# Attention: the softmax division moved to the output, value parts packed into one operand, and a new order of projections and transpositions on two banks

**Profiler page.** One profiled execution on the slowest core, in us unless ns is written; L12 is line 12 of the kernel. 1 busy time (PEld: TensorE's weight loads), 2 busy tenths in 40 slices (PEclk: granted clock), 3 DMA queues, 4 the chain that ended last, 5 costly groups with the idle time before them and its releaser, 6 DMA issues. The chain is left out here.

```text
span 4380.7 us, 84722 instructions
## 1 busy us (share of the span) xinstructions
PE 4015.9 (92%) x26560; PEld 3515.2 (80%) x26560; DVE 3132.5 (72%) x7202; ACT 2575.3 (59%) x7152; POOL 2197.3 (50%) x2335
## 2 busy tenths in 40 slices
PE   5999999999999987999999999999959999999998
PEld 4888888888888875888888888888848888888887
DVE  5888888888888886788778778778844444444444
ACT  4777777777777763444444444444436666666665
POOL 5556555565555632455455555545534444444443
PEclk9999999999999998999999999999969999999999
DMA  3443344333443333444454454454431111111111
GB/s 106 102 97 86 86 99 107 96 86 86 101 109 92 86 82 121 110 118 103 109 123 103 107 125 103 102 128 104 100 107 32 36 41 36 43 36 36 41 36 39
DMA packets 156248, 379.27 MB, mean 87 GB/s; under 512 B 32212, under 2 KB 36948, under 8 KB 154388
## 3 DMA queue, kind: packets, MB, share of 16 engines
q1 hardware_dynamic: 156196, 378.62, 34.2%
HBM read 126.84 MB, written 50.86 MB: 41 GB/s over the span
## 5 line engine op out<-in xcount | busy, mean ns | idle before, releaser
L1625 DVE TENSOR_TENSOR e_diff<-e_recon_bank,e_xT 128x512 f32<-128x512 f32 x512 | 333.1, 689 | 598.7 <-PE e_recon_bank L47 580.8
L966 ACT ACTIVATE r_sT_hi<-r_scores 128x384 fp32r<-128x384 f32 x512 | 251.7, 492 | 687.3 <-DVE r_scores L1077 687.3
L1577 ACT ACTIVATE e_diff<-e_diff,e_dcol 128x256 f32<-128x256 f32 x1024 | 510.5, 501 | 220.8 <-DVE e_diff L1625 220.8
L373 ACT ACTIVATE a_prob<-a_scores,a_nmax 128x256 f32<-128x256 f32 x512 | 242.4, 473 | 289.1 <-DVE a_nmax L435 289.0
L442 DVE TENSOR_SCALAR a_prob<-a_prob,a_rden 128x256 f32<-128x256 f32 (+1 forms) x1024 | 394.7, 427 | 18.1
L45 PE MATMUL a_proj<-a_w_hi,a_xt_hi 128*128 128x512 f32 x768 | 322.0, 419 | 74.9 <-DVE a_w_lo L524 33.0
L1077 DVE TENSOR_TENSOR r_scores<-r_scores,r_mtab 128x256 f32<-128x256 f32 x512 | 218.5, 427 | 236.1 <-PE r_scores L1236 235.9
L307 POOL TENSOR_TENSOR a_rstd<-a_var,a_power 128x16 f32<-128x16 f32 x128 | 373.1, 2915 | 10.0
L1540 POOL TENSOR_TENSOR e_h_hi<-e_h,e_ones 128x256 fp32r<-128x256 f32 x256 | 159.2, 622 | 419.9 <-ACT e_h L1570 419.9
L45 PE MATMUL e_recon_bank<-e_h_hi,e_dec_hi 128*128 128x256 f32 x1024 | 295.6, 289 | 33.9 <-POOL e_h_lo L1542 33.8
L45 PE MATMUL a_out<-a_pT_hi,a_v_hi 128*128 128x256 f32 (+1 forms) x1024 | 290.8, 284 | 29.8 <-DVE a_oT_lo L452 17.7
(11 more groups left out here) (219 smaller groups left out, 14587.7 us busy)
## 6 DMA issues: line engine op xcount, KB each, us to landing
a_stack<-a_qkT_hi SPq DMA_DIRECT2D x512, 128.0 KB, 2.5
r_stack<-r_qkT_hi SPq DMA_DIRECT2D x512, 128.0 KB, 2.6
r_xbuf<-x SPq DMA_DIRECT2D x65, 512.0 KB, 7.7
a_stack<-a_qkT_lo SPq DMA_DIRECT2D x256, 128.0 KB, 2.5
r_stack<-r_qkT_lo SPq DMA_DIRECT2D x256, 128.0 KB, 2.4
a_xt_raw<-xT SPq DMA_DIRECT2D x33, 512.0 KB, 6.1
r_ct_raw<-ctxT SPq DMA_DIRECT2D x33, 512.0 KB, 6.9
a_xtok<-x SPq DMA_DIRECT2D x32, 512.0 KB, 7.4
```

What stands on the lines that cost most here:

```text
L373: act.activation(prob[:, slot, 0:2 * P], SB[slot % 2][:, 0:2 * P], ACT.Exp, bias=nmax[:, slot, 1:2], accum_out=den[:, slot, 1:2])
L966: act.activation(sT_hi[:, k], SB[k][:, 0:3 * P], ACT.Copy).then_inc(s_shi, 1)
L1577: last = act.activation(diff[:, k, c * T:(c + 1) * T], diff[:, k, c * T:(c + 1) * T], ACT.Square, bias=dcol[:, at:at + 1], accum_out=sq[:, ...
L1625: dve.tensor_tensor(diff[:, k], RB[k][:], xT[:, par, 2 * k:2 * k + 2].rearrange("p c t -> p (c t)"), ALU.subtract).then_inc(s_diff, 1)
```

**Starting point.**

| what | value |
|---|---|
| time, median of 3 | 4381.09 us |
| the profiled execution, its own time | 4382.45 us |
| span of the profiled execution | 4380.7 us |
| PE busy | 4015.9 us (92%) |
| DVE busy | 3132.5 us (72%) |
| ACT busy | 2575.3 us (59%) |
| POOL busy | 2197.3 us (50%) |
| mean granted TensorE clock | 0.982 of full speed |

**Reference program.**

```python
k = _ln((x @ Wk.T).reshape(b, t, h, s), kln_w, kln_b)
q = _ln((x @ Wq.T).reshape(b, t, h, s), qln_w, qln_b)
v = (x @ Wv.T).reshape(b, t, h, s)
dot = einsum('bqhs,bkhs->bhqk', q, k) / sqrt(s)
dot = where(causal, -inf, dot)
attn = softmax(dot, axis=-1)
out = einsum('bhqk,bkhs->bqhs', attn, v).reshape(b, t, e)
x = _layernorm(x + out @ Wu.T)
```

**Patch.** The probabilities are no longer divided before they are turned. The sums of each row are kept for all heads, inverted once for each sequence, widened to 128 x 1024, turned by eight TensorE transpositions, and multiplied onto the transposed output. High and low values of a head lie side by side in one stationary operand of 65 columns, so that a product with the probabilities has four matmuls where it had six; the low rows come out beside the high rows and are added by VectorE. The projections of queries and keys all use one bank, each two slots after the one before; the transpositions use the other. The rounding copy of queries and keys moves from ScalarE to VectorE, and the low parts of the output move to GpSimd.

```diff
-        OUT_SLOTS = {7: 0, 9: 1, 11: 2, 13: 3, 15: 4, 1: 5, 3: 6, 5: 7}
-        QK_SLOTS, QK_BANK = (0, 2, 4, 6), (0, 1, 0, 1)
-        U_SLOTS, U_BANK = (8, 10), 1
-        TURN_SLOTS, TURN_BANK = (6, 8, 9, 11), 0
-        V_SLOTS, V_BANK = (12, 14), (1, 0)
+        OUT_SLOTS = {6: 0, 8: 1, 10: 2, 12: 3, 14: 4, 0: 5, 2: 6, 4: 7}
+        SUM_SLOTS = {7: 0, 9: 1, 11: 2, 13: 3, 15: 4, 1: 5, 3: 6, 5: 7}
+        QK_SLOTS = (0, 2, 4, 6)
+        R_SLOTS, R_BANK = (3, 5), 1
+        TURN_SLOTS, TURN_BANK = (7, 8, 10, 11), 1
+        U_SLOTS, U_BANK = (10, 12), 0
+        V_SLOTS, V_BANK = (8, 14), (0, 1)
...
-            def divide(g, slot):
-                dve.wait_ge(s_exp, g + 1)
-                dve.reciprocal(rden[:, slot], den[:, slot]).then_inc(s_rden, 1)
-                dve.wait_ge(s_rden, g + 1)
-                for t, cs in ((1, slice(0, 2 * P)), (0, slice(2 * P, 3 * P))):
-                    last = dve.tensor_scalar(prob[:, slot, cs], prob[:, slot, cs], rden[:, slot, t:t + 1], None, ALU.mult)
-                last.then_inc(s_pn, 1)
+            def reciprocals(hj, par):
+                dve.wait_ge(s_exp, 16 * (2 * hj + par + 1))
+                dve.reciprocal(rden[:], den[:, par]).then_inc(s_rden, 1)
+
+            def widen(hj, par):
+                dve.wait_ge(s_rden, 2 * hj + par + 1)
+                dve.wait_ge(s_store[par], 16 * (hj + 1))
+                dve.tensor_copy(x1_sb[:, par].rearrange("p t (h s) -> p t h s", h=HEADS),
+                                rden[:].unsqueeze(3).broadcast_to([P, TT, HEADS, S])).then_inc(s_wide, 1)
...
-            def out_lo(hj, par, p):
-                dve.wait_ge(s_ohi, 8 * (2 * hj + par) + p + 1)
-                (place, src), (high, _) = of_pair(oT_lo, par, p), of_pair(oT_hi, par, p)
-                dve.tensor_tensor(place, src, high.bitcast(F32), ALU.subtract).then_inc(s_olo, 1)
+            def out_sum(hj, par, p):
+                dve.wait_ge(s_low, 8 * (2 * hj + par) + p + 1)
+                rows, c = slice(S * (p // 2), S * (p // 2) + S), 2 * (p % 2)
+                dve.tensor_tensor(out[rows, par, c:c + 2].rearrange("p c t -> p (c t)"), OB[p % 2][0:S, :], low[:, p % 2],
+                                  ALU.add).then_inc(s_sum, 1)
+
+            def normalise(hj, par, k):
+                dve.wait_ge(s_rT, 2 * (2 * hj + par) + k + 1)
+                dve.wait_ge(s_sum, 8 * (2 * hj + par) + 7 + k)
+                cs = out[:, par, 2 * k:2 * k + 2].rearrange("p c t -> p (c t)")
+                dve.tensor_tensor(cs, PB[R_BANK][:], cs, ALU.mult).then_inc(s_on, 1)
+
+            def out_hi(hj, par, k):
+                dve.wait_ge(s_on, 2 * (2 * hj + par) + k + 1)
+                cs = slice(2 * k, 2 * k + 2)
+                dve.tensor_copy(oT_hi[:, cs], out[:, par, cs]).then_inc(s_ohi, 1)
...
             def values(g, par, s, k):
 
-                c, out = s % C, OB[s // 2 % 2][:, s % 2 * T:s % 2 * T + T]
-                fs = slice(c * P, (c + 1) * P)
+                rows = OB[s // 2 % 2][0:2 * S + 1, s % 2 * T:s % 2 * T + T]
+                first, second = (v_pack[:, par, 2 * S * (HEADS * t + head_of(s)):2 * S * (HEADS * t + head_of(s)) + 2 * S + 1]
+                                 for t in range(TT))
                 pe.wait_ge(s_plo, g + 1)
-                split_product(pe, out, [(v_hi[:, par, 0, fs], v_lo[:, par, 0, fs])],
-                              [(pT_hi[:, k, 0:T], pT_lo[:, k, 0:T])], stop=False)
-                last = split_product(pe, out[:, P:T], [(v_hi[:, par, 1, fs], v_lo[:, par, 1, fs])],
-                                     [(pT_hi[:, k, T:T + P], pT_lo[:, k, T:T + P])], start=False)
+                pe.matmul(rows, first, pT_hi[:, k, 0:T], start=True, stop=False, skip_group_check=True)
+                pe.matmul(rows, first, pT_lo[:, k, 0:T], start=False, stop=False, skip_group_check=True)
+                pe.matmul(rows[:, P:T], second, pT_hi[:, k, T:T + P], start=False, stop=False, skip_group_check=True)
+                last = pe.matmul(rows[:, P:T], second, pT_lo[:, k, T:T + P], start=False, stop=True, skip_group_check=True)
...
+            def turn_rden(hj, par, k):
+
+                pe.wait_ge(s_wide, 2 * hj + par + 1)
+                for c in (2 * k, 2 * k + 1):
+                    for t in range(TT):
+                        at = (c % 2) * T + t * P
+                        last = pe.transpose(PB[R_BANK][:, at:at + P], x1_sb[:, par, t, c * P:(c + 1) * P], idf[:])
+                last.then_inc(s_rT, 1)
...
                     if proj and s in QK_SLOTS:
                         g = QK_SLOTS.index(s)
-                        if g < 2:
-                            pe.wait_ge(s_vlo, 2 * n)
+                        if g:
+                            pe.wait_ge(s_var, 4 * n + g)
                         else:
-                            pe.wait_ge(s_var, 4 * n + g - 1)
+                            pe.wait_ge(s_vlo, 2 * i + 1)
+                            if prev:
+                                pe.wait_ge(s_res, 2 * i - 2)
                         project(*nxt, g)
```

More of the change, by code:

```diff
@@ L100, in self_attention @@
         stack = sb("stack", [3 * S, 2, HC, C, T], F32R)
-        v_hi = sb("v_hi", [P, 2, TT, D], F32R)
-        v_lo = sb("v_lo", [P, 2, TT, D], F32R)
+        low = sb("low", [S, 2, 2 * T])
+        v_pack = sb("v_pack", [P, 2, TT * HEADS * 2 * S + 2], F32R)
+        v_parts = [v_pack[:, par, 0:TT * HEADS * 2 * S].rearrange("p (t h s) -> p t h s", t=TT, h=HEADS) for par in range(2)]
         nmax = sb("nmax", [P, 4, 2])
-        den = sb("den", [P, 4, 2])
-        rden = sb("rden", [P, 4, 2])
+        den = sb("den", [P, 2, TT, HEADS])
+        rden = sb("rden", [P, TT, HEADS])
         prob = sb("prob", [P, 4, 3 * P])
@@ L108, in self_attention @@
         pT_lo = sb("pT_lo", [P, 2, 3 * P], F32R)
-        oT_hi = sb("oT_hi", [P, 2, C, T], F32R)
-        oT_lo = sb("oT_lo", [P, 2, C, T], F32R)
+        out = sb("out", [P, 2, C, T])
+        oT_hi = sb("oT_hi", [P, C, T], F32R)
+        oT_lo = sb("oT_lo", [P, C, T], F32R)
         stats = sb("stats", [P, 2, 6])
@@ L164, in self_attention @@
         s_o = sem("out_pair")
+        s_low = sem("low_rows")
+        s_sum = sem("out_summed")
+        s_wide = sem("rden_widened")
+        s_rT = sem("rden_turned")
+        s_on = sem("out_normalised")
         s_ohi = sem("out_hi")
@@ L191, in heads, with head_of @@
             return ap[:].rearrange("p (h s) -> p h s", h=HEADS)
-        def of_pair(oT, par, p):
-            rows, c = slice(S * (p // 2), S * (p // 2) + S), 2 * (p % 2)
-            return oT[rows, par, c:c + 2].rearrange("p c t -> p (c t)"), OB[p % 2][rows, :]
+        def head_of(s):
+            return HC * (s % C) + s // C
         def all_steps(eng, step):
@@ L277, in _ @@
                 sp.wait_ge(s_store[k], 16 + 16 * (NB // 2))
-            sp.wait_ge(s_fill, 16)
+            sp.wait_ge(s_const, 16 * (3 + 4 * HC))
         @block.gpsimd
@@ L310, in normalise, with out_lo @@
                                    ALU.mult).then_inc(s_qkn, 1)
+            def out_lo(hj, par, k):
+                pool.wait_ge(s_ohi, 2 * (2 * hj + par) + k + 1)
+                cs = slice(2 * k, 2 * k + 2)
+                pool.tensor_tensor(oT_lo[:, cs], out[:, par, cs], oT_hi[:, cs].bitcast(F32), ALU.subtract).then_inc(s_olo, 1)
             def row_rstd(hj, par, t):
@@ L319, in step @@
                 i = 2 * hj + par
-                for s in range(HEADS if here else 13):
+                for s in range(HEADS if here else 15):
                     if proj and s == 0:
                         pool.wait_ge(s_v, 2 * i + 2)
+                    if prev and s in (5, 7):
+                        out_lo(*before(hj, par), (5, 7).index(s))
                     if proj and s - 1 in QK_SLOTS:
@@ L326, in step @@
                         split_qk(*after(hj, par), TURN_SLOTS.index(s - 1))
-                    if proj and s in (9, 11, 14, 15):
-                        split_x(hj + 1, par, (9, 11, 14, 15).index(s))
+                    if proj and s in (9, 10, 13, 15):
+                        split_x(hj + 1, par, (9, 10, 13, 15).index(s))
                     if prev and s - 2 in U_SLOTS:
                         row_rstd(*before(hj, par), U_SLOTS.index(s - 2))
-            pool.wait_ge(s_power, 3)
+            pool.wait_ge(s_power, 4)
             for par in range(2):
@@ L344, in _, with raw, affine @@
         def _(act):
-            def raw(hj, par, g):
+            def raw(hj, par, g, bank=0):
                 n = 2 * hj + par
                 act.wait_ge(s_proj, 4 * n + g + 1)
-                act.activation(qkn[:, g], PB[QK_BANK[g]][:], ACT.Copy).then_inc(s_raw, 1)
+                act.activation(qkn[:, g], PB[bank][:], ACT.Copy).then_inc(s_raw, 1)
                 act.wait_ge(s_raw, 4 * n + g + 1)
-                act.activation(PB[QK_BANK[g]][:], PB[QK_BANK[g]][:], ACT.Square, scale=float(S) ** -0.5).then_inc(s_sq, 1)
-            def affine(hj, par, g, later=True):
```

(131 more changed lines are left out.)

7 lines of the change are left out of this document (3 added, 4 removed).

**Estimate beforehand.** Attention was taken as bound by TensorE, VectorE close behind; net 4.6 us saved on TensorE, waits about unchanged, so a sequence falls 4.7 us to about 45, about 146 us over 31 sequences: 4235 us, 4160 to 4310 in 8 of 10.

**Outcome.** About level: a run takes 0.29% more time than it did.

The changed kernel took 4392.84 us (median of 10, 4389.37 to 4394.99) where the kernel before took 4380.22 us (median of 10). The ratio is 1.0029, with a 95% interval of 1.0019 to 1.0038: slower by 0.3%, and outside the range that was forecast.

What follows compares the result with a forecast made beforehand.

Steps and rivals of the forecast that it cites:

- TensorE's saving: Packed value matmuls save 5.3 us a sequence, eight new transpositions cost 0.7; net 4.6 us on TensorE.
- VectorE's relief: Divisions and small reciprocal go, some 15 us a sequence, against about 6 added; VectorE falls from 44 to some 35 us.
- in all 4 to 6 us, where some 5 of waits stood before: TensorE's waits per sequence: about 1 us at three of four projections, and as much at the unites.
- The loop through the one bank: Query and key projections share one bank, two slots apart; the next waits for copy, square and variance, about 1 us.
- behind ScalarE's and VectorE's other work: Copy, square (0.58 us) and variance (0.68 us) of the last projection come after those engines' other work of the slot.
- the strongest way to the other side: VectorE serves variance last; three projections wait some 3.5 us each, 5.3 us lost against 4.6 saved: about 4400 us; slower 0.05.

**Why the prediction was wrong.**

**The forecast was a gain of 146 us, to 4235 us (4160 to 4310); the kernel took 4392.84 us against 4380.22.** The main cause is TensorE's waiting at the bank that projections and unites (the output products) share. Of its eight groups of twelve matmuls in a sequence seven wait: six for the operation with which VectorE frees the bank, and one for GpSimd. VectorE comes to that operation late in its slot, behind the sum of the output rows and the low part of the probabilities. The number that shows it: with the variance, the values' low part and the residual moved right behind VectorE's row maxima, and nothing else changed, the kernel took 4196.44 us, 196 us less.

**TensorE's saving: right in kind, a little too large.** Forecast were 5.3 us a sequence from the packed values and 0.7 for the new transpositions. Two slots with one projection took 5.38 us of TensorE before (from the scores at 712.71 to those at 718.09) and 4.81 after (711.81 to 716.62), so the values save 0.57 x 8 = 4.6 us, or 0.29 a head where 0.33 was forecast; four new transpositions take 0.35 us (728.95 to 729.30), eight 0.7. Net 3.9 us, where 4.6 were forecast. The first two rows are of the kernel before, the last two of the changed kernel:

```profile
712.71 0.28 PE L564 MATMUL a_scores<-a_mskb,a_idb 128*128 128x256 bf16 x1
718.09 0.28 PE L564 MATMUL a_scores<-a_mskb,a_idb 128*128 128x256 bf16 x1
...
728.95 0.60 PE L630 MATMUL a_proj<-a_idf,a_x_sb 128*128 128x128 f32 x4
729.30 0.36 PE L617 MATMUL a_out<-a_pT_hi,a_v_pack 128*65 128x256 f32 x1
```

**VectorE's relief: right.** It was forecast to fall from 44 to some 35 us a sequence. It is busy 337.37 of 500 us, 33.9 us of a sequence of 50.3. But VectorE's busy time did not set the pace; the moment at which it comes to the variance did, and VectorE was even idle for 2.17 us ahead of its maxima at 722.26 us of the changed kernel's trace.

**The step that failed: "in all 4 to 6 us, where some 5 of waits stood before".** This was the forecast of TensorE's waits in a sequence. The loop through the one bank was named, and waits of about 1 us at three of four projections and at the two unites, five in all. There are seven. The two that were not named are the first value projection, which waits for the fourth variance, and the first projection of the next sequence, which waits for GpSimd's split of the input; and the first unite waits for the values' low part. They are longer too. Where nothing is waited for, a projection starts 0.26 us after the transpositions ahead of it (712.11 to 712.37). At 725.04 us one starts 1.97 us after them (723.07), so it has waited 1.7 us; the one at 731.38 has waited 1.1 us in the same way. Counted so, the four waits for a variance are 4.7 us a sequence, those at the unites 1.6 and 1.3, and the one for GpSimd 1.3: 8.9 us, where 4 to 6 were forecast. The whole can also be had as what is left: TensorE's own work is 8 x 4.81 us and six times four transpositions of 0.35 us, in all 40.6 us, and with a sequence at 50.3 us that leaves 9.7 us, with gaps too small to be told apart. (The table of waits has 142 us for some 20 sequences, 7.1 us each; it counts from the modelled end of the last matmul, which lies after the next could start.) By the same count the kernel before had 8 x 5.38 + 4 x 0.35 = 44.4 us of work and left 5.3 us in 49.7. The 3.9 us saved turned into 4.4 us of new waits.

**What the sum left out is where the diff moves the variance.** Before, VectorE took it after maxima and division, ahead of the low part of the probabilities; now it comes behind the sum of the output rows and the low part of the probabilities, once in a sequence also behind the inverse; ahead of the values' low part and of the first residual stands the rounding copy of queries and keys too. The prediction said only "behind ScalarE's and VectorE's other work". In the changed kernel's trace, at a variance that stands behind the inverse, the squares were ready at 722.81 and the variance started at 724.36, 1.55 us later. The forecast named this as the strongest way to the other side, "VectorE serves the variance last in its slot", and gave it about 4400 us (its three waits of 3.5 us make 10.5 us and not the 10.3 of its sum, 6 us in the total). That is what happened, with seven waits of 0.8 to 1.7 us rather than three of 3.5.

**The bank counts beside the order.** With only the new slots and banks in the kernel before, where the variance still comes ahead of the low part of the probabilities, the kernel took 4492.94 us, 113 us more than before. VectorE's maxima and divisions stand ahead of the variance there, and a sequence took 52.9 us at the full clock, 3.2 more than before. The three projections behind a variance wait 0.58 us each, 1.7 us in all; the largest single wait is the one for GpSimd's split of the input, 1.9 us, and in the kernel before TensorE waited neither for a variance nor for that split. So the bank is a part of that cost, and the wait for GpSimd another. The Trainium skill, Perfetto Trace Analysis, section Matmuls, advises to rotate independent matmul groups through different PSUM banks, so that emptying one overlaps the matmuls of the next; those 0.58 us at three projections in a row on one bank agree with it. With the same slots and banks, the changed kernel took 4196 us once VectorE freed the bank first, so it is the length of the loop that costs, and not the one bank as such.

**Half of TensorE's saving lay outside of what sets the pace.** With three matmuls a head added, which give back what the packing saved (0.29 us a head, an estimate of some 145 us over all heads), the changed kernel took 70 us more. Added for even heads alone, whose values stand between a projection and the next scores, they cost 65 us; for odd heads alone, whose values stand in front of TensorE's wait, 1 us. So in this order of work only some 70 of the 145 us that TensorE was spared could be seen in the time at all. With VectorE freeing the bank first, the same three matmuls for every head cost 79 us; TensorE was then busy for 497.89 of 500 us and waited 4.0 us in 1000, so there it was the limit itself.

**What stays open.** Why TensorE waits for GpSimd's split at the first projection was not tried apart. In the changed kernel the split runs from 717.72 to 718.44 and ends 0.06 us ahead of that projection, and GpSimd comes to it behind the layer norm's power, which waits for VectorE's statistics; with VectorE freeing the bank first, TensorE waits for the split for 1.2 us in 1000, where it was 21.5. That the wait follows from VectorE's order is shown by no more than this. How the 196 us divide between the variance, the values' low part and the residual was not tried either, since all three were moved together.

**What to carry to other kernels.**

When work is moved between engines, follow each shared PSUM bank once around (who fills it, who reads it last, what stands ahead of that last reader in its engine's order, what waits for the bank) and compare that loop with the work of the busiest engine; where the loop is the longer, a relief of the busiest engine counts only for the part of its work that lies in the loop (here 65 to 70 of 145 us). VectorE, only 67% busy, set the pace here by the place that it gave to one operation. Where a matmul group waits, try the operation that frees its bank early in the reader's slot: here the move to right behind VectorE's row maxima was worth 196 us, 4.5%.

**What the runs showed of the hardware.**

- The place of work in TensorE's order decided its price: the same three matmuls for half of the heads cost 65 us ahead of the scores and 1 us ahead of a wait.
- VectorE took its compute instructions in the order written. The squares for the variance were ready at 722.81, and three other operations, which stand ahead in the order, came first (from 722.91, 723.63 and 724.10). By the Trainium skill, PSUM — Partial Sum Buffer, section Engine vs sequencer instructions, the queues of ScalarE, VectorE and GpSimd are strictly first in, first out; this trace agrees.
- Loading a stationary operand of 65 columns took 137 ns, one of 128 columns 188 to 190 ns, so it does not halve with the columns. The narrow matmuls on it start 0.06 us apart (721.64 and 721.70, by the timeline of the changed kernel), where with 128 columns, in the kernel before, they start at 712.41, 712.48 and 712.59 and the scores at 712.71: 0.07, 0.11 and 0.12 us apart.
- The rounding copy of 128x512 took 414 ns on VectorE, from SBUF to SBUF, and 633 ns on ScalarE before; widening the inverse sums to 128x1024 in SBUF took VectorE 683 ns, as long as one of its passes over 512 columns of PSUM (676 to 683 ns). This table of the changed kernel (groups between 300 and 1300 us) has the load of 65 columns, the rounding copy and the widening:

```profile
L617 PEld LDWEIGHTS a_out<-a_pT_hi,a_v_pack 128*65 128x65 f32 x319 | 43.6, 137 | 5.5
...
L436 DVE CAST a_qkT_hi<-a_qkn 128x512 fp32r<-128x512 f32 x79 | 32.7, 414 | 0.0
...
L462 DVE COPY a_x_sb<-a_rden 128x1024 f32<-128x1024 f32 x20 | 13.7, 683 | 0.0
```

- TensorE's clock fell in some sequences and not in others behind the same wait. With only the new slots and banks in the kernel before, TensorE was idle for 1.6 us ahead of the first projection in both kinds (by the mark in the timeline, from the modelled end of the matmul before). In some sequences the matmuls behind it then started 0.43 us apart for some 3 us (from 442.12, at a granted clock of 0.54 between 442.1 and 444.8 us: the lower of the two levels, 1.2 GHz, and some of the upper), and the sequence took 54.4 us with a mean of 0.97. In others they started 0.23 us apart (from 1247.31, at 1.00, which is 2.4 GHz), and it took 53.0 us.
